# A chunked linear attention and expert kernel: where the low halves of the scores are made, how the stacks are filled, and who loads the results

**Profiler page.** The page is one execution under the profiler, slowest core; times in us unless marked ns, Lnnn a source line. Parts: engine busy times, 40 slices in busy tenths (PEclk is TensorE's granted clock), DMA queues, the critical chain, the costliest instruction groups (busy, mean ns, idle before and its releaser), DMA issues.

```text
span 725.3 us, 15315 instructions
## 1 busy us (share of the span) xinstructions
PE 574.3 (79%) x4689; PEld 442.2 (61%) x4689; DVE 490.0 (68%) x1554; ACT 364.3 (50%) x768; POOL 356.4 (49%) x361
## 2 busy tenths in 40 slices
PE   1749888888896979778975359999989599999750
PEld 0626665665564756555653247888867488888540
DVE  5538578878779788887775973567764133334888
ACT  2438485475472765655743226655544255555320
POOL 4012211225636456365557715677777656555550
PEclk9969898888898898998987759999999799999985
DMA  9743315035153272352559225567766455569997
GB/s 278 220 82 79 69 30 117 3 77 131 61 126 99 60 167 80 80 136 67 127 152 362 91 63 149 157 193 216 208 191 202 154 167 165 164 191 397 406 393 260
DMA packets 63517, 115.48 MB, mean 159 GB/s; under 512 B 10832, under 2 KB 42960, under 8 KB 61904
## 3 DMA queue, kind: packets, MB, share of 16 engines
q1 hardware_dynamic: 42640, 70.62, 36.2%
q0 software_dynamic: 13056, 36.46, 13.7%
q10 hardware_dynamic: 7744, 7.44, 3.0%
HBM read 61.06 MB, written 53.41 MB: 158 GB/s over the span
## 4 chain that ended last, share of the span: by engine, by line
PE 41%; DVE 28%; DMA 11%; ACT 7%; issue 5%; POOL 4%; SPq 2%; ACTq 0%; DVEq 0%; POOLq 0%
PE gate_up L1567 12%; PE y L1584 6%; PE misc L1547 3%; PE scores L1118 3%; PE misc L1081 2%; POOL expert_results L1409 2%; DMA expert_results<-q_stack,target 2%; DMA k_parts<-kT_lo 2%; DMA k_stack<-k_parts 2%; DVE sc_lo L775 2%; DMA front_parts<-rows_by_expert 2%; PE misc L1179 2%; POOL rows_by_expert L490 2%; PE misc L1197 2%; ACT token_rows L614 2%
## 5 line engine op out<-in xcount | busy, mean ns | idle before, releaser
L1409 POOL DMA_INDIRECT expert_results<-q_stack,target x144 | 142.9, 992 | 87.3 <-ACT q_stack L1431 54.9
L496 POOL TENSOR_TENSOR sc_lo<-scores_f,sc_hi 128x512 f16<-128x512 f32 x64 | 76.0, 1193 | 204.1 <-ACT scores_f L593 203.9
L1567 PE MATMUL gate_up<-we,bT 128*128 x576 | 152.1, 387 | 0.9 <-ACT bT L1417 0.7
L490 POOL DMA_INDIRECT rows_by_expert<-token_rows,row_index x128 | 126.5, 988 | 36.3 <-issue 34.9
L1567 PEld LDWEIGHTS gate_up<-we,bT 128*128 128x128 f32 x576 | 104.3, 194 | 17.2 <-issue 6.2
L589 ACT ACTIVATE sc_hi<-scores 128x512 f16<-128x512 f32 x128 | 68.8, 591 | 51.9 <-PE scores L1125 51.9
L1584 PE MATMUL y<-we,actT 128*128 x288 | 77.4, 392 | 8.4 <-DVE actT L1499 6.2
L1417 ACT ACTIVATE bT<-misc 128x512 f32<-128x512 f32 x72 | 42.9, 597 | 74.3 <-PE misc L1547 72.2
L1431 ACT ACTIVATE q_stack<-y,weight_target 128x256 f32<-128x256 f32 x144 | 60.6, 470 | 39.0 <-DMA expert_results<-q_stack,target 14.0
L1492 DVE TENSOR_TENSOR act<-silu,gate_up 128x256 f32<-128x256 f32 x72 | 30.3, 421 | 62.8 <-ACT silu L1423 62.7
L1118 PE MATMUL scores<-ident_rep,causal 128*128 128x512 bf16 x128 | 47.7, 461 | 27.9 <-DMA k_stack<-k_parts 16.0
(11 more groups left out here) (232 smaller groups left out, 1255.9 us busy)
## 6 DMA issues: line engine op xcount, KB each, us to landing
front_parts<-rows_by_expert SPq DMA_DIRECT2D x144, 134.0 KB
results<-expert_results SPq DMA_DIRECT2D x16, 1024.0 KB, 10.0
we<-wexp SPq DMA_DIRECT2D x16, 384.0 KB, 10.7
x_all<-x SPq DMA_DIRECT2D x8, 512.0 KB, 9.2
q_stack<-q_parts SPq DMA_DIRECT2D x16, 256.0 KB
k_stack<-k_parts SPq DMA_DIRECT2D x16, 256.0 KB
out<-x_all ACTq DMA_DIRECT2D x16, 256.0 KB, 7.0
expert_results<-q_stack,target POOLq DMA_INDIRECT x144
```

The costliest lines, as they stand in the source:

```text
L490: pool.indirect_dma_start(out=xg[:, :], out_offset=bass.IndirectOffsetOnAxis(ap=idx[:, f % 2, j * TOPK + k:j * TOPK + k + 1], axis=0), in_ ...
L496: pool.tensor_tensor(sc[j % 2][1][:, 2 * i + 1, :], s32[i][:, :], sc[j % 2][0][:, 2 * i + 1, :], ALU.subtract).then_inc(s_slp, 1)
L1409: pool.indirect_dma_start(out=y4[:, :], out_offset=bass.IndirectOffsetOnAxis(ap=ids[n % NEXT][:, h, :], axis=0), in_=yb[n % NYB][:, h, :], ...
L1567: i = pe.matmul(out, xT[n % NXT][:, k, h * P:(h + 1) * P], w, start=(k == 0), stop=(k == KD - 1))
```

**Starting point.**

| what | value |
| --- | --- |
| median of 3 runs | 727.62 us (723.22 to 728.47) |
| the profiled execution's own time | 727.09 us |
| its span in the profile | 725.3 us |
| busy: TensorE / VectorE / ScalarE / GpSimd | 574.3 / 490.0 / 364.3 / 356.4 us |
| granted clock of TensorE, mean | 0.882 |

**Reference program.**

```python
x = x + attention(layernorm(x))        # q, k -> elu + 1; chunks of 128 tokens
# per chunk and head:
scores = (q @ k.T) * tril
num = q @ S + scores @ v ;  den = q @ z + scores.sum(-1)
out = (num / den + 1e-12) @ Wo.T ;  S += k.T @ v ;  z += k.sum()
x = x + moe(layernorm(x))
# moe: sigmoid(x @ Wg.T) + bias; best 2 of 4 groups, best 4 experts in them,
# weights = scores of the 4 / their sum
y = sum over the 4 of weight * (silu(x @ gate.T) * (x @ up.T)) @ down.T
```

**Patch.** GpSimd no longer makes the low halves of scores in the odd banks; VectorE makes all four from PSUM, and ScalarE's f32 copies of these scores go. The orders of all engines are written anew, one list for each engine and phase; GpSimd's scatters of a tile's chunks 0 and 1 come one pass earlier (`d0p`, `d1p`), so that 24 and not 32 of them are left for the expert pairs. Each slice of a stack is copied straight from the SBUF tile of q or k, in 12 transfers a tile in place of 8 loads behind 8 stores to DRAM. The results' loads are issued by ScalarE, from pair 60 on (before by SyncE, from pair 63 on), and the sums begin at pair 63 (before 64).

```diff
-STACK_LOADS = 8
+STACK_LOADS = 12
...
+ORDERS = {
+    "tensor": {
...
+        "both": ["xT", "nm0", "sc1", "aT3p", "q0", "q1", "pr3p", "k0", "k1", "aT0", "sc2", "nm1", "gT0p", "pr0", "gR0p", "v0",
+                 "gB0p", "sc3", "v1", "aT1", "nm2", "pr1", "kt0", "kt1", "sc0n", "aT2", "gC0p", "nm3", "pr2"],
...
+    "scalar": {
...
+        "both": ["xTs", "sl1", "ah3p", "su1", "q0", "q1", "qs0", "k0", "qs1", "k1", "gG0p", "sl2", "gA0p", "ks0", "ah0", "ks1",
+                 "gS0p", "su2", "gL0p", "vs0", "lnG2", "sl3", "ah1", "vs1", "su3", "kts0", "kts1", "sl0n", "su0n", "ah2"],
...
+    "vector": {
...
+        "both": ["xTs", "sl1", "su1", "qe0", "at0", "po3p", "ss0", "qe1", "qs0", "qs1", "gN0p", "ke0", "sl2", "ke1", "lnS2",
+                 "ks0", "ks1", "po0", "ss1", "su2", "at1", "vs0", "r0p", "sl3", "r1p", "ss2", "vs1", "su3", "at2", "r2p", "r3p",
+                 "po1", "r4p", "kts0", "lnN2", "r5p", "kts1", "sl0n", "r6p", "r7p", "ss3", "r8p", "at3", "po2", "su0n", "r9p"],
...
+    "gpsimd": {
+        "front": [],
+        "first": [],
+        "both": ["d2m", "d3m", "d0p", "d1p"],
+        "late": ["d2m", "d3m", "d0p", "d1p"],
+        "last": ["d2m", "d3m", "d0p", "d1p"],
+    },
+}
...
-        def store(part, parts, par, scratch, stored):
+        def stack(i, part, parts, par, dst):
             for half in range(2):
-                sp_.dma_start(scratch[par, half, part, :, :].rearrange("d (x n) -> (d x) n", x=HX),
-                              parts[part][half * HX * HD:(half + 1) * HX * HD, :, :].rearrange("p k t -> p (k t)")).then_inc(stored, 16)
-
-        def stack(rows, first, scratch, par, dst):
-
-            for half in range(2):
-                sp_.dma_start(dst[64 * half + rows.start:64 * half + rows.stop, :, :].rearrange("p x t -> p (x t)"),
-                              scratch[par, half, first:first + (rows.stop - rows.start) // HD, :, :].rearrange("i d n -> (i d) n")
+                sp_.dma_start(dst[64 * half + i * HD:64 * half + (i + 1) * HD, :, :].rearrange("d (x k) t -> d x (k t)", x=HX),
+                              parts[part][half * HX * HD:(half + 1) * HX * HD, :, :].rearrange("p k t -> p (k t)")
                               ).then_inc(s_stk[par], 16)
...
+            if f >= 2:
+                sp_.wait_ge(s_scr, 4 * JT * (f - 1))
             sp_.wait_ge(s_hi, f * 4 + 2)
-            store(0, qT, par, q_scratch, s_qst)
+            stack(0, 0, qT, par, q_stack[par])
+            stack(2, 0, qT, par, q_stack[par])
             sp_.wait_ge(s_qlo, f * 2 + 2)
-            store(1, qT, par, q_scratch, s_qst)
+            stack(1, 1, qT, par, q_stack[par])
             sp_.wait_ge(s_hi, f * 4 + 4)
-            store(0, kT, par, k_scratch, s_kst)
-
-            sp_.wait_ge(s_qst, f * 64 + 64)
...
+            stack(0, 0, kT, par, k_stack[par])
+            stack(1, 0, kT, par, k_stack[par])
             sp_.wait_ge(s_klo, f * 2 + 2)
...
+            stack(2, 1, kT, par, k_stack[par])
...
-        def score_lo(c, j, i):
-            pool.wait_ge(s_s32, 2 * c + i + 1)
-            pool.tensor_tensor(sc[j % 2][1][:, 2 * i + 1, :], s32[i][:, :], sc[j % 2][0][:, 2 * i + 1, :], ALU.subtract).then_inc(s_slp, 1)
...
-                if r % 2:
-                    if c:
-                        act.wait_ge(s_slp, 2 * (c - 1) + r // 2 + 1)
-                    act.activation(s32[r // 2][:, :], b_sc[r][:, :], ACT.Relu).then_inc(s_s32, 1)
...
         def score_lo(c, j, banks):
             for r in banks:
-
-                if r % 2:
-                    continue
                 dve.wait_ge(s_sch, c * 4 + r + 1)
...
-FIRST_RESULTS, FIRST_SUM = 63, 64
+FIRST_RESULTS, FIRST_SUM = 60, 63
...
+        def load(u):
+            if u == 0:
+                scattered(act, PAIRS_5)
+            if u == 2 * EARLY:
+                scattered(act, PAIRS_6)
+            if u == 2 * EARLY + 2:
+                scattered(act, PAIRS)
+            results(act, u)
...
-            if n > FIRST_SUM:
-                store(n - FIRST_SUM - 1)
-        for u in range(PAIRS - FIRST_SUM, NU):
+            if n >= FIRST_RESULTS:
+                load(n - FIRST_RESULTS)
+            if n > FIRST_SUM + 1:
+                store(n - FIRST_SUM - 2)
+        for u in range(PAIRS + 1 - FIRST_RESULTS, NU):
+            if u > FIRST_SUM - FIRST_RESULTS + 1:
+                store(u - (FIRST_SUM - FIRST_RESULTS) - 2)
+            load(u)
+        for u in range(NU - (FIRST_SUM - FIRST_RESULTS) - 2, NU):
             store(u)
```

More of the change, by code:

```diff
@@ L77, in head_rows @@
     return r % 2, r // 2 * 2 + h % 2
[L93 to L96, removed]
[5 rows of a table removed]
-LAST = ["sc1", "sl1", "aT3p", "nm0", "su1", "ah3p", "at0", "pr3p", "ss0", "d0m", "po3p", "cnt0", "gG0p", "gN0p", "gA0p",
[4 rows of a table removed]
+ORDERS = {
+    "tensor": {
[9 rows of a table added]
+    },
+    "scalar": {
[9 rows of a table added]
+    },
+    "vector": {
[14 rows of a table added]
+    },
+    "gpsimd": {
[4 more added lines that the diff above has]
+        "last": ["d2m", "d3m", "d0p", "d1p"],
+    },
+}
 LATER = {-1: ["cnt0", "gG0", "gN0"], 0: ["gA0"], 1: ["gT1", "gS1"], 2: ["gT2", "gS2"], 3: ["gR0", "gL0"], 4: ["gB0", "r0"], 5: ["r1"],
@@ L110 @@
          15: ["tb1"], 16: ["tb2"], **{17 + n: [f"ge{n}"] for n in range(2 * GROUPS)}, 29: ["of0"], 30: ["of1"]}
-for _n in range(2 * JT * TOPK):
+LEFT = JT // 2 * TOPK
+for _n in range(2 * JT * TOPK - LEFT):
     LATER.setdefault(_n, []).append(f"d{_n}")
@@ L115 @@
 BANK_KINDS = ("xT", "gT", "q", "k", "v", "kt", "aT", "pr", "gR", "gC")
-OWN = {"tensor": ["sc1", "xT", "nm0", "aT3p", "q0", "q1", "pr3p", "k0", "sc2", "k1", "aT0", "nm1", "gT0p", "pr0", "v0",
[10 rows of a table removed]
 OFFSETS = {"": 0, "n": 1, "p": -1, "m": -2}
@@ L139, in split_name @@
     return kind, n, 1 if kind in FRONT_KINDS else OFFSETS[letter]
[L142 to L146, removed]
 def attention_turns(phase):
-    names = [u for name in order(phase, "tensor") if split_name(name)[0] in BANK_KINDS
+    names = [u for name in ORDERS["tensor"][phase] if split_name(name)[0] in BANK_KINDS
              for u in ([name + "a", name + "b"] if split_name(name)[0] in ("xT", "gT") else [name])]
@@ L162, in build @@
     y4 = nc.dram_tensor("expert_results", [T * TOPK + 2 * IDLE, D], F32).ap()
-    q_scratch, k_scratch = (nc.dram_tensor(f"{n}_parts", [2, 2, 2, HD, HX * KD * TT], F16).ap() for n in "qk")
     x_v = x.rearrange("(c p) d -> p c d", p=P)
@@ L244, in attention @@
 def attention(st, sb_, ps_, sem, g):
-    x_v, x_all, x_c, ident, lneps, b_m, q_scratch, k_scratch, rows, fp, pad_rows, pad_first, row_table, rowid, words, wordf, xg, s_att, s_tab, s_sct, s_dm, s_fill = (
-        g[k] for k in ("x_v", "x_all", "x_c", "ident", "lneps", "b_m", "q_scratch", "k_scratch", "rows", "fp", "pad_rows",
+    x_v, x_all, x_c, ident, lneps, b_m, rows, fp, pad_rows, pad_first, row_table, rowid, words, wordf, xg, s_att, s_tab, s_sct, s_dm, s_fill = (
+        g[k] for k in ("x_v", "x_all", "x_c", "ident", "lneps", "b_m", "rows", "fp", "pad_rows",
                        "pad_first", "row_table", "rowid", "words", "wordf", "xg", "s_att", "s_tab", "s_sct", "s_dm", "s_fill"))
@@ L298, in attention @@
     numbers = sc[1][1][:, 0:2, :].rearrange("p r c -> p (r c)")[:, 0:2 * NNUM].bitcast(I32)
-    s32 = [sb(f"scores_f32_{i}", [P, 4 * C], F32) for i in range(2)]
     sm = sb("state", [P, KD, SBW], F32)
@@ L333, in attention @@
     s_klo = sem("k_lo_ready")
-    s_qst = sem("q_stored")
-    s_kst = sem("k_stored")
     s_stk = [sem("even_tile_stacked"), sem("odd_tile_stacked")]
@@ L340, in attention @@
     s_scl = sem("scores_lo_ready")
-    s_s32 = sem("scores_f32_ready")
-    s_slp = sem("scores_lo_of_gpsimd_ready")
     s_nm = sem("num_ready")
@@ L377, in run @@
     def run(phase, t, stages, engine):
-        for name in order(phase, engine):
+        for name in ORDERS[engine][phase]:
             kind, n, off = split_name(name)
@@ L403, in load @@
             sp_.dma_start(x_c[:, t * JT:(t + 1) * JT, :], x_v[:, t * JT:(t + 1) * JT, :]).then_inc(s_x[t], 16)
-        def store(part, parts, par, scratch, stored):
+        def stack(i, part, parts, par, dst):
             for half in range(2):
-                sp_.dma_start(scratch[par, half, part, :, :].rearrange("d (x n) -> (d x) n", x=HX),
-                              parts[part][half * HX * HD:(half + 1) * HX * HD, :, :].rearrange("p k t -> p (k t)")).then_inc(stored, 16)
-        def stack(rows, first, scratch, par, dst):
-            for half in range(2):
-                sp_.dma_start(dst[64 * half + rows.start:64 * half + rows.stop, :, :].rearrange("p x t -> p (x t)"),
-                              scratch[par, half, first:first + (rows.stop - rows.start) // HD, :, :].rearrange("i d n -> (i d) n")
+                sp_.dma_start(dst[64 * half + i * HD:64 * half + (i + 1) * HD, :, :].rearrange("d (x k) t -> d x (k t)", x=HX),
```

(39 more changed lines are left out.)

**Effect.** New time over old: 0.9741, so faster.

The changed kernel took 707.46 us (median of 4 runs, 705.07 to 709.46) against 726.52 us before (4 runs): a ratio of 0.9741, 95% interval 0.9691 to 0.979. The profiled execution took 707.87 us, its span is 706.1 us, 19.2 us less than before; the mean granted clock of TensorE rose from 0.882 to 0.909 of full speed.

The account below looks back on a forecast made before the run. In the attention tiles, about 49 us each, it took no engine as full and the chain as running mostly through VectorE. Its terms: 727.6 + 9 - 10 - 9 - 6 = 711.6 us; it predicted 711 us, range 694 to 728.

Parts of the forecast that it names:

- largest step: Attention tiles: low halves moved to VectorE add 5.5 us a tile, part comes back; net +1.5 us a tile, +9 us over six.
- a saving of 6 us: End of the kernel: own queue for the results' loads and three pairs' earlier start remove most of a 10.73 us stall; 6 us.
- The rival: Unused-subtractions test, middle tiles: scores and products waited for GpSimd's half behind its scatters; then 706 to 709 us; no chance given.
- 10 us off: Stacks without the DRAM trip: some 4 us less at each of the first two tiles and the last, 12 us, counted as 10.
- 9 us off: Last attention pass: scores' 15 us wait behind GpSimd's low half and eight scatters goes, router and table work keeps part; 9 us.

**Why the prediction was right, and where not.**

The prediction said 711 us, from 694 to 728, and faster; it was 707.5 us, ratio 0.974. The direction and the range held. Its largest step had the wrong sign, a saving of 6 us was not there, and two costs that it did not see took their place in the sum. That it came within 4 us is luck.

**The main cause.** GpSimd's subtraction of the odd halves of scores held back VectorE. A 128x4 operation of VectorE that began 0.07 us behind it ended with it and took 1.12 us in place of 0.16; over five middle tiles such waits made 28.5 us of what the profile books as VectorE's busy time. With this part of the change alone, orders, stacks and loads as before, the kernel took 709.7 us (ratio 0.981) and the five tiles 223.6 us against 242.3 before and 223.9 with the whole change. With subtractions of the same size given back to GpSimd on tiles that nobody reads, the changed kernel took 739.9 us and the five tiles 254.0 us: no score waited for GpSimd there, so holding VectorE back is enough for the whole loss. The rival, that scores waited for GpSimd's halves behind its scatters, falls for the middle tiles: in the trace before no engine waits there for a subtraction of GpSimd. Two things that went with it have no price of their own. ScalarE was lighter by eight ACTIVATEs of 599 ns a tile. And TensorE's mean granted clock over the five tiles was 0.86 before, 0.89 after, 0.92 with the low halves alone and 0.82 with the unused subtractions, with TensorE busy 201.9, 194.3, 188.7 and 204.7 us. The Trainium skill, SBUF — State Buffer, Who interferes with whom, states that an instruction of VectorE with two inputs in SBUF contends with a GpSimd instruction that reads SBUF, that one in a two-port mode contends with GpSimd too, and that whichever comes second then fully blocks. The traces agree: `newton` (two inputs in SBUF) took 941 ns beside GpSimd and 162 without, and the halves of scores, with one input in PSUM, 683 and 681.

**The middle tiles, the step that failed.** "I put the net at +1.5 us a tile" added 5.5 us of low halves to VectorE's 41 us as if these were 41 us of work, and took only part of it back. They held 5.7 us a tile of waiting for GpSimd (28.5 over five), which ended with its subtraction. VectorE's sum fell from 200.0 to 195.8 us, and the tile became 3.7 us shorter (48.5 to 44.8). The sign could be read from the trace before: `choice` (128x64) at 859 ns and `newton` (128x4) at 941 stood among neighbours of the same shapes at 225 and 170.

**The first tiles and the stacks.** The prediction took 10 us off for copies without the trip through DRAM, at the first two tiles and the last. With the trip put back the changed kernel took 713.7 us (0.986) and the first tiles 7.0 us more: TensorE stood 3.9 us longer for the stack of the first tile and 2.7 for that of the second. The last ones took nothing more (85.1 against 85.0 us). So some 4 us a tile was nearly right for two of the three tiles, and the third had none.

**The start, not foreseen.** GpSimd's IOTA, which writes index numbers that VectorE needs ahead of the first tile, began at 14.27 us in place of 6.36, behind a gap that the profile calls issue, and the first tile was normalised 6.9 us later. The gap is there in all five kernels whose GpSimd program had no subtraction and in none of the three that had one. With a single unused subtraction added, the changed kernel took 701.6 us (0.965); GpSimd then stood 11.2 us ahead of that subtraction, where nobody waited for it.

**The last chunks.** In the last tile the prediction's chain had GpSimd's low half ahead of eight scatters, whose landing ScalarE awaits before it writes the router's rows anew, with the next scores behind these. It took 9 us off for that. From the last middle tile to the first expert pair it was 6.9 us. With the low halves alone moved it was only 2.3 us (91.9 to 89.6), and TensorE's longest wait for those rows fell from 7.7 to 4.8 us; with the whole change it was 1.3. The other 4.6 us came with the orders or the earlier scatters, which were not told apart. So the reason it gave carries a third of what was measured.

**The expert pairs, not foreseen.** Pairs 1 to 60 took 4.9 us more. With 8 scatters fewer left to them, those of the last tile came up at pair 8, ahead of their targets (pair 12), and GpSimd stood 9.9 us with the expert results behind it. With these scatters five pairs later the kernel took 696.7 us (0.959), 10.6 us less from the first pair to the end.

**The loads of the last pass.** The prediction took 6 us off for a queue of their own and an earlier start, since "TensorE stood 10.73 us for a block". That row is a transfer's time from issue to landing; TensorE stood 2.3 us for it. The term is zero in sum: with the loads alone put back the kernel took 706.5 us (0.977), and from pair 60 to the end 73.9 us against 74.1. Inside that stretch the change took 2.6 us off the last twelve pairs (46.3 to 43.7) and put 2.8 us on what follows (27.6 to 30.4). The transfers were full, at 400 to 410 GB/s, in both, and in both the last load waited for VectorE to free a buffer of results. The prediction named the full transfers and still counted the stall as gain. The Trainium skill, DMA: Bandwidth & Descriptors, Issuing engines are not separate DMA queues, states that transfers issued from several engines run on the same 16 DMA engines and that a second issuer saves only the issuing time. The trace agrees: 402 to 410 GB/s with ScalarE as issuer, 401 to 408 with SyncE.

In sum: forecast +9, -10, -9 and -6 us; measured -18.4, -6.6, -6.9 and +0.8, with +6.9 (the start) and +4.9 (the pairs) that it did not have.

**What to carry to other kernels.**

Before adding work to an engine, compare its small operations with others of the same shape: one that takes 941 ns in place of 160 is a wait that the profile books as work, and the sum of busy times is then no measure of load. Read a transfer's row in the chain as the transfer's time, and take the wait for it from the view of waits. Where fewer transfers are left for a later stage, check that each one's inputs are there at its new place, since an in-order engine stands for all behind it. Where the transfers are already full, another queue or an earlier start moves a stall and does not remove it.

**What the runs showed of the hardware.**

- A subtraction of 128x512 on GpSimd (1.17 to 1.19 us) holds even a 128x4 operation of VectorE to its own end: 941 to 1064 ns in the mean of five, in place of 160 to 174. Two in a row held a 128x16 operation for 2.96 us. The halves of scores, which read one input from PSUM, kept their 681 to 683 ns.
- GpSimd's first IOTA started 0.3 us behind the MEMSET ahead of it in the three kernels whose program holds a TENSOR_TENSOR of GpSimd, and about 8 us behind it in the five without (7.89 to 8.22 us). One such operation, standing later, is enough, and GpSimd then stood 11.17 us ahead of it. The reason is open.
- Scatters of GpSimd take 0.96 us and follow one another at 1.26 us. With three a pair that is 3.8 us against TensorE's 3.25 us a pair, which fits that 9.9 us of GpSimd's standing went with 10.6 us of the kernel's time.
